# Half-width norm products of q and k, items five slots ahead of their chunk, and both ends by halves of the tokens

**Trace summary.** One profiled execution on the slowest core, in us unless ns is written; L12 is line 12 of the kernel. 1 busy time (PEld: TensorE's weight loads), 2 busy tenths in 40 slices (PEclk: granted clock), 3 DMA queues, 4 the chain that ended last, 5 costly groups with the idle time before them and its releaser, 6 DMA issues.

```text
span 1065.0 us, 34572 instructions
## 1 busy us (share of the span) xinstructions
PE 985.1 (92%) x15258; PEld 740.6 (70%) x15258; DVE 830.4 (78%) x1706; ACT 686.7 (64%) x1524; POOL 78.6 (7%) x174
## 2 busy tenths in 40 slices
PE   4687799999999999999999999999999998888856
PEld 4433367777777777777777777777777777777745
DVE  5467888888888888888888888888888986666523
ACT  2346757777777777777777777777777775454341
POOL 7000000000000000000000000000000000000000
PEclk9898889999999999999999999999999999999878
DMA  6100101100000002000001012000000000000001
GB/s 166 36 1 0 48 22 29 40 12 13 12 3 29 30 29 59 12 13 12 12 6 25 30 29 69 12 12 13 12 13 2 13 12 12 20 5 2 2 1 40
DMA packets 29034, 24.15 MB, mean 23 GB/s; under 512 B 4626, under 2 KB 24276, under 8 KB 28884
## 3 DMA queue, kind: packets, MB, share of 16 engines
q1 hardware_dynamic: 28884, 21.94, 7.4%
HBM read 20.82 MB, written 1.11 MB: 21 GB/s over the span
## 4 chain that ended last, share of the span: by engine, by line
PE 81%; DVE 3%; ACT 1%; issue 0%; POOL 0%; ACTq 0%
PE psum L779 13%; PE psum L797 10%; PE psum L820 7%; PE psum L838 7%; PE psum L829 7%; PE psum L897 6%; PE psum L875 3%; PE psum L789 3%; PE psum L862 3%; PE psum L848 3%; PE psum L869 3%; PE psum L855 2%; PE psum L785 2%; PE psum L921 2%; PE psum L924 2%; PE psum L892 2%
## 5 line engine op out<-in xcount | busy, mean ns | idle before, releaser
L779 PE MATMUL psum<-hT,gw 128*128 128x512 f32 x384 | 185.7, 610 | 6.0 <-ACT rr L618 4.9
L1219 DVE COPY_PREDICATED pairs<-masks,psum 128x256 f32<-128x256 uint8 x192 | 102.2, 533 | 48.7 <-PE psum L797 45.7
L797 PEld LDWEIGHTS psum<-kq,ks 128*64 128x64 f32 x3072 | 108.9, 138 | 43.3 <-issue 35.6
L797 PE MATMUL psum<-kq,ks 128*64 128x64 f32 x3072 | 130.7, 227 | 7.3 <-ACT kst L585 4.7
L1175 DVE SCALAR_TENSOR_TENSOR qkv<-pad,chan,qkv 128x512 f32<-128x512 f32 x192 | 135.3, 746 | 1.5
L1201 DVE TENSOR_TENSOR kq<-kq,tot 128x512 f32<-128x512 f32 x160 | 109.7, 686 | 20.8 <-PE psum L797 20.4
L779 PEld LDWEIGHTS psum<-hT,gw 128*128 128x128 f32 x384 | 67.2, 193 | 65.8 <-issue 52.8
L820 PEld LDWEIGHTS psum<-tmat,pairs 64*64 64x64 f32 x2560 | 89.9, 135 | 26.7 <-issue 19.9
L838 PE MATMUL psum<-pairs,fmat 64*64 64x32 f32 x2560 | 101.6, 219 | 0.8 <-ACT pairs L527 0.5
L820 PE MATMUL psum<-tmat,pairs 64*64 64x32 f32 x2560 | 101.8, 220 | 0.0
L838 PEld LDWEIGHTS psum<-pairs,fmat 64*64 64x64 f32 x2560 | 89.8, 135 | 3.1 <-DVE fmat L1186 0.6
(11 more groups left out here) (154 smaller groups left out, 1769.6 us busy)
## 6 DMA issues: line engine op xcount, KB each, us to landing
bb<-beta_rows SPq DMA_DIRECT2D x32, 256.0 KB, 3.3
gw<-in_L_attn_Wq SPq DMA_DIRECT2D x16, 128.0 KB, 2.3
gw<-in_L_attn_Wk SPq DMA_DIRECT2D x16, 128.0 KB, 2.4
gw<-in_L_attn_Wv SPq DMA_DIRECT2D x16, 128.0 KB, 2.3
gwo<-in_L_attn_Wo SPq DMA_DIRECT2D x4, 512.0 KB, 6.1
x<-in_L_attn_hidden_states SPq DMA_DIRECT2D x4, 256.0 KB, 4.5
gfb<-in_L_attn_Wfb SPq DMA_DIRECT2D x16, 64.0 KB, 2.3
ggb<-in_L_attn_Wgb SPq DMA_DIRECT2D x4, 256.0 KB, 5.0
```

Of the source, the lines that this page charges most:

```text
L779: last = eng.matmul(two(bank[to]), gw[:, t, kt, hh * D:(hh + 1) * D], two(hT[:, kt])[:, :, h * PW:(h + 1) * PW], start=(kt == 0), stop=(kt ...
L797: last = eng.matmul(o[rows(b), :, u], ks[:, p, tokens(b, u)], half(kq[:, p, :, tokens(b, u)], h, 1), start=True, stop=True)
L1219: return eng.copy_predicated(half(o, h, 1), mask, bank[L_BANK[l]][:, 0:UC].rearrange("p (a n t) -> p a n t", a=2, t=h))
```

**Starting point.**

| what | value |
|---|---|
| time, median of 3 runs | 1074.37 us (1073.9 to 1078.7) |
| the profiled execution's own time | 1067.03 us |
| its span | 1065.0 us |
| TensorE matmul (PE) busy | 985.1 us, 92% |
| TensorE weight loads (PEld) busy | 740.6 us, 70% |
| VectorE (DVE) busy | 830.4 us, 78% |
| ScalarE (ACT) busy | 686.7 us, 64% |
| share of PE in the chain that ended last | 81% |

**Computes.**

```python
x = x + 0.5 * ffn(layernorm(x))
x = x + attn(layernorm(x))
x = x + 0.5 * ffn(layernorm(x))

def ffn(x):                          # 6 low-rank experts, 2 chosen for each token
    gates = softmax(x @ W_router + b_router)
    w = top2(gates)                  # other experts get 0
    return x @ W_base + b_base + (x @ A_s) @ B_s + sum_e (x @ A_r[e] * w[e]) @ B_r[e]

def attn(x):
    q, k = (x / sqrt(sum(x * x) + 1e-6) for x in (x @ Wq, x @ Wk))   # over the 128 of a head
    v = x @ Wv
    q, k, v = (silu(causal_conv_4_taps(y)) for y in (q, k, v))
    beta = sigmoid(x @ Wb)
    g = -exp(A_log) * softplus((x @ Wfa) @ Wfb + dt_bias)
    for t in tokens:                 # for every sequence and head
        S = S * exp(g[t])
        S = S + beta[t] * outer(k[t], v[t] - k[t] @ S)
        o[t] = q[t] * 128 ** -0.5 @ S
    return (rmsnorm(o) * rms_scale * sigmoid((x @ Wga) @ Wgb)) @ Wo
```

**Change tried.** The norms of q and k had two products of a 128x128 matrix of ones with the squares, each giving 128 equal rows; now each uses 64 columns of ones, and both write one PSUM bank, q's sums on the lower 64 partitions, k's on the upper. ScalarE takes one logarithm of the bank and then four exponentials over 64 partitions (before: two logarithms and two exponentials over 128), which put the result on all partitions.

```diff
-                    eng.matmul(bank[NQ_BANK][:, :], ones[:, :], sq[:, 0], start=True, stop=True).then_inc(q_norm_done, 1)
-                    after(diag_ready, im5 - 4)
-                    after(k_squared, im5 + 1)
-                    eng.matmul(bank[NK_BANK][:, :], ones[:, :], sq[:, 1], start=True, stop=True).then_inc(k_norm_done, 1)
+            def channel_sums():
+                for t in range(2):
+                    last = eng.matmul(bank[NN_BANK][rows(t), :], ones[:, 0:C], sq[:, t], start=True, stop=True)
+                return last
...
-                    eng.activation(rr[:, 0], bank[NQ_BANK][:, :], ACT.Ln, bias=eps[:, 0:1]).then_inc(q_norm_ln, 1)
-                    eng.activation(rr[:, 0], rr[:, 0], ACT.Exp, scale=-0.5).then_inc(q_norm_ready, 1)
...
-                    eng.activation(rr[:, 1], bank[NK_BANK][:, :], ACT.Ln, bias=eps[:, 0:1]).then_inc(k_norm_ln, 1)
-                    eng.activation(rr[:, 1], rr[:, 1], ACT.Exp, scale=-0.5).then_inc(k_norm_ready, 1)
+                    eng.activation(rl, bank[NN_BANK][:, :], ACT.Ln, bias=eps[:, 0:1]).then_inc(norm_ln, 1)
+            def inverse_norm(t):
+                for h in range(2):
+                    last = eng.activation(rr[rows(h), t], rl[rows(t)], ACT.Exp, scale=-0.5)
+                return last
```

An item is now worked in slots five to three ahead of its chunk (before: six to four), so the pipeline fills in slots -5 to -1. The order within a slot is new on TensorE, VectorE, ScalarE and GpSimd, the PSUM banks are dealt out anew, and the waits with them. Of TensorE's slot:

```diff
+                if 0 <= n1 < NCK:
+                    inverse_turned(q, 2).then_inc(turned2_done, 1)
+                    after(natural2_ready, n1 + 1)
+                    inverse_y(3).then_inc(y3_done, 1)
                 if 0 <= n0 < NCK:
                     after(kb_ready, n0 + 1)
                     diagonal(p).then_inc(diag_done, 1)
+                    after(v_copied, n0 + 5)
                     level_products(p, 0).then_inc(level0_done, 1)
+                if 0 <= n1 < NCK:
+                    after(decayed4, n1 + 1)
+                    level_products(q, 5).then_inc(level5_done, 1)
...
-            slot(-6)
-            eng.wait_ge(in_low, 16 * N_LOW)
-            low_rank(wfa)
-            slot(-5)
-            eng.wait_ge(low_copied, B)
-            low_rank(wga)
...
+            for t in range(-5, 0):
+                slot(t)
```

```diff
-            ffn_rest(0)
-            for i in range(2):
-                ln_turn(1, i)
-            for i in range(2):
-                ln_turned(1, i)
+            ffn_base(0, 0)
+            ffn_turn(0, 0)
+            ffn_base(0, 1)
+            ffn_experts(0, 0)
+            ffn_turn(0, 1)
+            ffn_experts(0, 1)
+            eng.wait_ge(pool_free, 1)
+            keep_busy(8, 4)
+            ln_turn(1, 0)
+            ln_turned(1, 0)
+            eng.wait_ge(x_ready, 2)
...
             ln_turn(2, 0)
             slot(NCK + 1)
+            ln_turned(2, 0)
+            ffn_low(1, 0)
+            ffn_base(1, 0)
+            eng.wait_ge(x_added, NCK)
             ln_turn(2, 1)
-            for i in range(2):
-                ln_turned(2, i)
-                ffn_low(i)
-            ffn_rest(1)
+            ffn_turn(1, 0)
+            ln_turned(2, 1)
+            ffn_low(1, 1)
+            ffn_experts(1, 0)
+            ffn_base(1, 1)
+            ffn_turn(1, 1)
+            ffn_experts(1, 1)
```

More of the change, by code:

```diff
@@ L56 @@
 TT0, NMAT0, AQ0 = 0, 1, NL + 1
[L57 to L63, removed]
+L_BANK = (2, 0, 2, 0, 1, 0)
+Y_BANK = (None, 1, 3, 3, 3, 3)
+TM_BANK = (None, 3, 6, 4, 1)
+TT_BANK = (None, 1, 7, 1, 0, 3)
+T0_BANK, DG_BANK, KT_BANK, VR_BANK, U_BANK, O_BANK, OT_BANK, WO_BANK = 5, 6, 6, 1, 7, 5, 5, 5
+Q_BANK, K_BANK, NN_BANK, V_BANK, F_BANK, GT_BANK = 7, 4, 3, 2, 2, 4
+FRONT_BANKS = (0, 1, 5)
+TURN_BANKS = ((0, 2), (1, 3)), ((0, 2), FRONT_BANKS[0:2]), ((0, 1), (5, 6))
+LOW_BANKS = (4, 5), (2, 3)
+HW_BANKS = (6, 7), (7, 4)
 S_BANK = 6
@@ L407, in _ @@
             eng.memset(state[:, :, :], 0.0)
+            eng.memset(below[:, :], 1.0).then_inc(pool_chain, 1)
+            eng.wait_ge(pool_chain, 9)
+            square = below[:, :].rearrange("p (e f) -> p e f", e=E)
+            eng.affine_select(out=square, in_=square, compare_op=ALU.is_ge, fill=0.0, base=-1,
+                              pattern=[[1, E], [-1, E]], channel_multiplier=0)
             eng.drain().then_inc(pool_free, 1)
@@ L419, in slot @@
             def slot(t):
[L420 to L426, removed]
+                im5 = t + 5
+                n1 = t - 1
+                if 0 <= im5 < NCK:
+                    after(v_conv3_done, im5)
+                    history_in_of(im5).then_inc(history_in, 1)
+                if 0 <= n1 < NCK:
+                    after(ssq_ready, n1 + 1)
                     eng.tensor_tensor(ssq[:, 1], ssq[:, 0], eps_sum[:, :], ALU.add).then_inc(rms_chain, 1)
-                    eng.wait_ge(rms_chain, n0 + 1)
+                    eng.wait_ge(rms_chain, n1 + 1)
                     eng.tensor_tensor(ssq[:, 2], ssq[:, 1], mhalf[:, :], ALU.pow).then_inc(rms_ready, 1)
[L430 to L439, removed]
+                if 0 <= im5 < NCK:
+                    after(history_in, im5 + 1)
+                    if im5 <= 4:
+                        after(k_normed, im5 + 1)
+                    if im5 <= 5:
+                        after(v_copied, im5 + 1)
+                    eng.tensor_copy(hist[:, im5 % G], pad[:, :, :, PW:]).then_inc(history_out, 1)
+            for t in range(-5, NCK + 2):
                 slot(t)
@@ L484, in _, with decay_low, gate_low @@
             link(eng.activation(negA[:, :], negA[:, :], ACT.Copy, scale=-1.0))
[L485 to L497, removed]
+            for k in range(2):
+                ffn_exponent(0, k)
+            for k in range(2):
+                ffn_move(0, k)
+            for k in range(2):
+                ln_scales(1, k)
+            ln_move(1, 0)
+            def decay_low(h):
+                eng.wait_ge(low_done, 1 + 2 * h)
+                eng.activation(half_low(two(faT[:, :]), h), two(bank[FRONT_BANKS[2]]), ACT.Copy).then_inc(low_copied, 1)
+            def gate_low(h):
+                eng.wait_ge(low_done, 2 + 2 * h)
+                eng.activation(gaT[:, tiles_of(h), :, :], bank[FRONT_BANKS[h]][:, :].rearrange("p (b c i) -> p c b i", b=B, i=C),
+                               ACT.Copy).then_inc(low_copied, 1)
             def beta_exponent():
@@ L547, in slot @@
                 n2 = t - 2
-                if 0 <= n0 < NCK:
-                    table(SILU_TANH)
-                    eng.activation(gbi(kraw[:, 0]), chunk(qkv[:, 1], n0 % NCH), ACT.Silu)
+                if 0 <= n2 < NCK:
+                    after(natural4_done, n2 + 1)
+                    copy_natural(4).then_inc(natural4_ready, 1)
+                if 0 <= im4 < NCK:
+                    table(LN_EXP)
+                    after(norm_ln, im4 + 1)
+                    inverse_norm(0).then_inc(q_norm_ready, 1)
+                if 0 <= n1 < NCK:
+                    if n1 <= 0:
+                        after(t0_done, n1 + 1)
+                    after(y5_done, n1)
+                    eng.activation(tmat, bank[T0_BANK][:, 0:UC], ACT.Copy).then_inc(t0_ready, 1)
+                if 0 <= im3 < NCK:
+                    table(LN_EXP)
+                    if im3 <= 3:
+                        after(sp_ready, im3 + 1)
+                    eng.activation(half_of(dec[:, im3 % G], im3), two(sp), ACT.Exp, scale=negA[:, head_of(im3):head_of(im3) + 1])
+                if 0 <= n2 < NCK:
+                    eng.activation(kst, bank[KT_BANK][:, :], ACT.Copy)
+                    if n2 >= 31:
+                        after(turned4_done, n2 + 1)
+                    copy_turned(p, 4).then_inc(turned4_ready, 1)
+                if 0 <= im4 < NCK:
+                    after(v_done, im4 + 1)
+                    eng.activation(piece(2, im4), two(bank[V_BANK]), ACT.Copy, scale=tap_weight(2, TAPS - 1, im4))
+                    table(LN_EXP)
+                    inverse_norm(1).then_inc(k_norm_ready, 1)
                 if 0 <= n2 < NCK:
@@ L553, in slot @@
                     copy_turned(p, 5).then_inc(turned5_ready, 1)
+                if 0 <= n0 < NCK:
+                    table(SILU_TANH)
+                    after(conv3_done, n0 + 4)
+                    eng.activation(gbi(kraw[:, 0]), chunk(qkv[:, 1], n0 % NCH), ACT.Silu)
                 if 0 <= n1 < NCK:
@@ L594, in slot @@
                 if 0 <= n0 < NCK:
-                    eng.activation(tt[:, p], id64[:, :], ACT.Copy).then_inc(ti_ready, 1)
-                if 0 <= im5 < NCK:
-                    after(k_done, im5 + 1)
-                    eng.activation(sq[:, 1], bank[K_BANK][:, :], ACT.Square).then_inc(k_squared, 1)
+                    table(SILU_TANH)
+                    after(vt_done, n0)
+                    eng.activation(gbi(vs), chunk(qkv[:, 2], n0 % NCH), ACT.Silu).then_inc(vs_ready, 1)
+                if 0 <= im4 < NCK:
+                    if im4 == 0:
+                        ln_move(1, 1)
+                        decay_low(0)
+                    if im4 == 1:
+                        gate_low(0)
+                        decay_low(1)
```

(212 more changed lines are left out.)

533 lines of the change are left out of this document (183 added, 350 removed).

**Forecast.** The prediction took TensorE as the bound in the middle. Gains of 22 (slots), 12 (front) and 5 (end) made 39 us, less about 4 for new waits: 1074.4 - 35 = 1039 us, 1014 to 1070 in 8 cases of 10.

**Outcome.** The edit saved 4.8% of the run time.

The kernel after takes 1022.5 us (median of 4 runs, 1019.02 to 1025.84) against 1074.13 us before (1070.11 to 1078.7); the ratio is 0.952, 95% interval 0.946 to 0.957. The profiled executions lie closer together than the medians: their spans are 1065.0 us before (the fastest run of that kernel) and 1023.7 us after (the slowest of that one).

The account below looks back on a forecast made before the run.

Parts of the forecast that it names:

- TensorE bounds the middle, and what leaves it is gained: Middle, 400 to 600 us: TensorE busy all 200 us; work removed shortens the kernel while VectorE, some 24.5 us a slot, follows.
- 0.8 us off a slot, 22 us in all: Slots: norm products fall from 2.05 us to between 1.0 and 1.5; 0.8 us off each of 27 to 32 slots.
- ScalarE's added instruction is hidden: Slots: ScalarE gains one instruction of about 0.6 us a slot, which its slack hides.
- About 4 us for new waits in the reordered slots: Reordered slots: new waits were to take about 4 us back from the 39 us of gains.
- 12 us at the front, 5 us at the end: First chunk about 12 us earlier (one filling slot fewer, front halves overlapping); 5 us after the last layer norm.
- Slower through a closer schedule, 1115 us: Closer items, new order: TensorE waits 2.5 us for VectorE in each of 32 slots, 80 us lost; chance of slower 0.12.

**Why the prediction was right in direction and too small in size.**

**The main cause, stated outright.** More than half of the gain comes from the norm products on TensorE. With q's product put back to full width and all else of the change kept, the kernel took 1054.66 us instead of 1022.5 us, so on top of the rest this part of the change is worth 32 of the 51.6 us (28.9 of the 41.3 us between the profiled spans). It has two terms. The two half-width products write different halves of the output partitions and run at the same time: the pair holds TensorE for 0.86 us instead of 1.72 us. And they stand among products of their own width. Call a cluster of full-array products (128 rows by 128 columns of weights) among smaller ones an excursion: the slot, from one chunk's first product to the next one's, has three instead of four, at about 0.30 us each. Together that is 1.16 us, and a full slot went from 28.64 to 27.48 us.

The two parts of the change need each other: in the old order the half-width pair alone took 10 us off (1077.42 to 1067.19 us), and the rest of the change without it 23 us (1077.42 to 1054.66 us), less than the 51.6 us of both. What the rest gains without the pair lies at the ends of the kernel. With q's product at full width the profiled span is 12.4 us shorter than before: the first chunk starts 6.7 us earlier and the part behind the last chunk's first product takes 8.0 us less, but slots 0 to 26 take 3.6 us more.

Seven kernels stand against that account. The column "account" is 28.64 us, less 0.86 where the pair overlaps, and 0.30 more or less for each excursion above or below four. The 0.30 is what makes the row of the kernel after come out, so the five rows below it are the test.

| kernel | pair overlaps | excursions | account, us | measured full slot, us |
|---|---|---|---|---|
| before | no | 4 | 28.64 | 28.64 |
| after | yes | 3 | 27.48 | 27.48 |
| after, q's norm at full width | no | 4 | 28.64 | 28.68 |
| after, both products on one half | no | 3 | 28.34 | 28.34 |
| before, half-width pair alone | yes | 5 | 28.08 | 28.21 |
| after, key transposes beside the pair | yes | 4 | 27.78 | 27.78 |
| the same, q's norm at full width | no | 4 | 28.64 | 28.63 |

The fifth row is off by 0.13 us, so excursions do not all cost the same. Switches among the smaller shapes explain none of the differences: a full slot has eight of them in each of the seven timelines.

The Trainium skill, "TensorE: Matmul & The Clock Gate", Part 3, says that small products placed on different tiles of the array run at the same time, and that the first partition of the output picks the column tile. This case agrees: 0.86 us for the pair on two halves, and 0.86 us more in each slot with both on one half. The Trainium skill, "TensorEngine Tiling (Array Packing)", Key Properties, says "Mode switching requires drain". The price here fits that, 0.30 us a slot for one excursion more; the drain itself is seen in no trace.

**Where the forecast's 1039 us and the measured 1022.5 us part.** The forecast took 35 us off and 51.6 were measured. Between the profiled runs, which differ by 41.3 us, 6.3 of the missing 16.6 us are seen: the 27 slots with items gave 25.3 us and not 22, 4 us of new waits did not come, and the end gave 2.7 us more, while the front gave 2.0 us less and slots 27 to 30 took 1.7 us more. The other 10.3 us lie between the profiled runs and the medians, and they go with TensorE's granted clock. Averaged over a run it was 0.974 in the profiled run of before (1067.03 us), and lower in the 16 later runs of that kernel: from 0.971 at 1070.2 us to 0.963 at 1079.6 us. In the four runs of the kernel after it was 0.973 to 0.980. In the profiled runs before had 0.92 in the first 90 us and 0.89 in the last 115, after 0.94 and 0.95, and both had 1.00 from 400 to 600 us. The forecast had no term for the clock, and no run shows which part of the change moved it.

**TensorE bounds the middle, and what leaves it is gained.** Right. It was busy for all 200 us from 400 to 600 before and for 199.77 after, and VectorE followed at 174.03 us.

**0.8 us off a slot, 22 us in all.** This term was sized too small. The prediction took busy times, 2.05 us down to 1.0 to 1.5, and looked at the products alone. A full slot shrank by 1.16 us. The 27 slots with items shrank by 25.3 us and not by 31, since each eighth gained 0.48 us and the first and the last of them grew. What the pair stands beside was not in the sum: in the old order the same pair gave 0.43 us a slot and the kernel went from 1077.42 to 1067.19 us.

**ScalarE's added instruction is hidden.** Right: its busy time rose from 147.24 to 158.13 us in the 200 us from 400 to 600, and TensorE was still busy for 199.77 of them.

**About 4 us for new waits in the reordered slots.** Wrong: TensorE is idle for 0.23 us of those 200 us. Without the half-width pair the new order's full slots took 28.68 us, so it neither cost nor gained there; its use was to gather the full-array products and to give the pair its place. The 3.6 us more that slots 0 to 26 then took came mostly from the first, each eighth and the last; slot 26 went from 27.44 to 28.68 us, items being worked one slot closer to their chunk. In slots 28 to 30, which have no item products, TensorE waits less (1.9 us a slot instead of 2.8), and they take 22.85 instead of 24.21 us.

**12 us at the front, 5 us at the end.** 10.0 and 7.7 us were measured, in one profiled run of each kernel. Against the kernel after, the first chunk started 3.3 us later with q's norm at full width and 2.8 us later with the second layer norm whole ahead of the slots. Both are little above the scatter: moving the key transposes alone, which leaves the front as it is, changed that start by 1.7 us one way and by 1.1 us the other. The rest was not separated: the filling slot left out, the expert gates by halves, or the eight products without a use. The end's 7.7 us was not tested either; what the trace shows is that TensorE is idle for 7.5 us less in the last 115 us.

**Slower through a closer schedule, 1115 us.** It did not happen: it asked for 2.5 us of waiting in each slot, and the full slots have almost none.

**What to carry to other kernels.**

Where TensorE is full, two products that need only half of the output partitions should write different halves, back to back: the pair here took 0.86 us instead of 1.72. Place them among products of their own width and gather the full-array products, since one excursion more cost 0.30 us a slot here, and 0.43 us in the old order, where that was half of the pair's gain. Measure such a change from one group's start to the next group's start, neighbours included, because the busy time of the products alone leaves the switches out.

**What was not expected of the hardware.**

The price of a change of width shows as no wait. With the half-width pair put between full-array products of the old order, matmul busy time stays at 199.93 of 200 us; only the start-to-start times grow, of the transposes ahead of the pair from 0.49 to 0.66 us.

Slot 27, in which TensorE has only the last item's last products left beside the chunk work, took 31.2 us in the profiled run of the kernel after, against 25.5 us before. Windows of the kernel after there (span, busy us of PE, PEld, DVE, ACT and POOL, granted clock, DMA share, GB/s):

```profile
850.00:855.00 5.00, 2.74 (x41) 2.10 (x39) 4.23 (x10) 4.35 (x7) 0.00 (x0) 1.00 0.02 3
855.00:860.00 5.00, 4.36 (x80) 4.25 (x80) 5.00 (x12) 0.28 (x1) 0.00 (x0) 0.58 0.00 0
860.00:865.00 5.00, 4.42 (x23) 3.14 (x22) 2.16 (x5) 1.65 (x4) 0.00 (x0) 0.50 0.00 0
865.00:870.00 5.00, 5.00 (x86) 4.60 (x84) 2.42 (x7) 2.19 (x3) 0.00 (x0) 0.55 0.01 3
```

TensorE waited 0.9 and 2.0 us for VectorE's decays, and the granted clock then fell to 0.50, the 1.2 GHz level, for most of the 15 us from 855. With the key transposes moved beside the pair it waited 1.5 and 1.3 us in the same slot, and the clock stayed at 1.00 (the slot took 25.3 us):

```profile
854.00:859.00 5.00, 3.01 (x41) 2.13 (x39) 4.22 (x9) 4.52 (x7) 0.00 (x0) 1.00 0.01 3
859.00:864.00 5.00, 3.61 (x84) 3.36 (x85) 5.00 (x12) 1.74 (x5) 0.00 (x0) 1.00 0.00 0
```

After nearly equal waits the slot thus differed by some 6 us. It also took 25.3 us with both products on one half and with the second layer norm whole, and 28.3 us, at a granted clock of 0.88, with q's norm at full width. That may be why the runs of the kernel after lie at either 1019 us (granted clock 0.98) or 1025 us (0.973 and 0.975), but only one of them was profiled, so it stays open.
